# Making the second half's x in pieces, and five W2 blocks instead of eleven beside gate and up

### What is the reference?

```python
x = x + xattn(layernorm(x), ctx, ctx, ...)       # x, ctx: (16, 128, 1024) float32, 8 heads
x = x + ffn(layernorm(x), w1, s1, w2, s2, w3, s3)

def dequant_q40(w, s, out_features, in_features):
    msb = w >> 4
    lsb = (w & 15 ^ 8) - 8
    g = jnp.concatenate([msb, lsb], axis=1).reshape(-1, 64)
    return (g.astype(s.dtype) * s[:, None]).reshape(out_features, in_features)

def ffn(x, w1, s1, w2, s2, w3, s3):              # dim 1024, hidden 2752
    W1, W3 = dequant_q40(w1, s1, 2752, 1024), dequant_q40(w3, s3, 2752, 1024)
    W2 = dequant_q40(w2, s2, 1024, 2752)
    a = jnp.einsum('bsd,hd->bsh', x, W1)
    b = jnp.einsum('bsd,hd->bsh', x, W3)
    return jnp.einsum('bsh,dh->bsd', jax.nn.silu(a) * b, W2)
```

### What was edited?

The W2 blocks beside gate and up become five in steps 23 to 41, one at every fourth step, and one each in steps 42 and 43 (EARLY = 7). The other fifteen follow in down, two in three items (BLOCK_AT). The second half's x takes phases 0 to 6 instead of 0 to 5: GpSimd's combine is cut in two, and the normalising, the rounding and the transposes of parts a to d are spread singly over the steps. Before the x pieces of phases 3 to 5 GpSimd waits until VectorE has combined the next step's w (w_combined).

```diff
--- before.py
+++ after.py
@@ -316,19 +316,21 @@
 
 
 
+        EARLY = 7
+
         def blocks_of(n):
 
             found = [(n + 2, m) for m in range(1 if is_end(n + 2) else 2) if n + 2 < NS]
-            if n > NT and n < NS - 2 and n % 2:
-                found.insert(1, (n - NT) // 2)
+            if n > NT and n < NS - 2 and (n - NT) % 4 == 3:
+                found.insert(1, (n - NT) // 4)
             if n >= NS - 2:
-                found = [n - NS + 2 + DUOS - 1]
+                found = [n - NS + EARLY]
             return found
 
         stream = [(0, 0), (0, 1), (1, 0), (1, 1)]
         for n in range(NS):
             stream += blocks_of(n)
-        stream += range(DUOS + 1, 2 * DUOS)
+        stream += range(EARLY, 2 * DUOS)
         place_of = {block_name: g for g, block_name in enumerate(stream)}
 
         loads, seen = [], [0, 0]
@@ -395,12 +397,16 @@
             return quads[d][:, t, j, :]
 
 
+        BLOCK_AT = {3 * i // 2: name for i, name in enumerate(range(EARLY, 2 * DUOS))}
+
+
+
 
         PAIR_AT = (0, 5, 10, 15)
 
         def x_work(n):
 
-            return [(NP + r, n - at) for r, at in enumerate(PAIR_AT) if 0 <= n - at <= 5 and n < NT]
+            return [(NP + r, n - at) for r, at in enumerate(PAIR_AT) if 0 <= n - at <= 6 and n < NT]
 
 
         PART_OF = {SECOND: (0, 0), THIRD: (1, 0), SEVENTH: (1, 1), FOURTH: (0, 1)}
@@ -543,16 +549,18 @@
                     turn_w(name)
                     if n == 0 and at == 0:
                         keep_residual(B - 1)
+                    for p, phase in x_work(n):
+                        if at == 0 and phase in (5, 6):
+                            turn_x(p, "bd"[phase - 5])
                 if 1 <= n < NS - 1:
                     store_h(n - 1)
                 if n >= NT and n % 2 == 0:
                     load_first((n - NT) // 2)
-                for p, at in x_work(n):
-                    if at in (4, 5):
-                        for part in ("ab", "cd")[at - 4]:
-                            turn_x(p, part)
-                for p, at in x_work(n):
-                    if at == 0:
+                for p, phase in x_work(n):
+                    if phase in (4, 5):
+                        turn_x(p, "ac"[phase - 4])
+                for p, phase in x_work(n):
+                    if phase == 0:
                         load_pair(p)
 
             load_x(0)
@@ -612,14 +620,19 @@
 
             for n in range(NS):
                 load_tiles(n)
-            for name in range(DUOS + 1, 2 * DUOS):
+            for name in range(EARLY, 2 * DUOS):
                 load_sc(name)
                 turn_w(name)
-            store_h(NS - 2)
-            store_h(NS - 1)
+                if name == DUOS - 1:
+                    store_h(NS - 2)
+                    store_h(NS - 1)
+                if name == 2 * DUOS - 3:
+                    for u in range(UNITS):
+                        load_acc(SECOND, u)
             for s in PART_OF:
-                for u in range(UNITS):
-                    load_acc(s, u)
+                if s != SECOND:
+                    for u in range(UNITS):
+                        load_acc(s, u)
                 for u in range(UNITS):
                     store(s, u)
             for u in range(UNITS):
@@ -657,12 +670,14 @@
                     r = rinv[:, hf * HH:(hf + 1) * HH].unsqueeze(2).to_broadcast([P, HH, LH])
                     nc.gpsimd.tensor_tensor(p, p, r, ALU.mult).then_inc(s_prob, 1)
 
-            def combine_x(p):
-
-                pool.wait_ge(s_x2, 2 * p + 2)
-                after(pool, s_xlo["d"], p)
-                nc.gpsimd.tensor_tensor(x_block(p, 4), half_of(p, 1, 0), half_of(p, 0, 0), ALU.subtract).then_inc(s_t, 1)
-                nc.gpsimd.tensor_tensor(x_block(p, 5), half_of(p, 1, 1), half_of(p, 1, 0), ALU.subtract).then_inc(s_t, 1)
+            def combine_x(p, late):
+
+                if not late:
+                    pool.wait_ge(s_x2, 2 * p + 2)
+                    after(pool, s_xlo["d"], p)
+                    nc.gpsimd.tensor_tensor(x_block(p, 4), half_of(p, 1, 0), half_of(p, 0, 0), ALU.subtract).then_inc(s_t, 1)
+                    nc.gpsimd.tensor_tensor(x_block(p, 5), half_of(p, 1, 1), half_of(p, 1, 0), ALU.subtract).then_inc(s_t, 1)
+                    return
                 pool.wait_ge(s_t, 4 * p + 2)
                 nc.gpsimd.tensor_tensor(x_block(p, 6), half_of(p, 1, 1), x_block(p, 4), ALU.subtract).then_inc(s_t, 1)
                 pool.wait_ge(s_t, 4 * p + 3)
@@ -718,26 +733,37 @@
                     last = nc.gpsimd.tensor_tensor(h[:, 1, tok], t_raw[:, q % 3, tok], h[:, 0, tok], ALU.subtract)
                 last.then_inc(s_lo["t"], 1)
 
+            def w_combined(n):
+
+                if is_end(n):
+                    pool.wait_ge(s_wy, n + 1)
+                else:
+                    pool.wait_ge(s_wz, whole(n))
+
             def step(n):
-                for p, at in x_work(n):
-                    if at == 3:
-                        rstd_2(2 * p)
-                        rstd_2(2 * p + 1)
                 if n > 0:
                     w_low(n, "y0")
+                for p, phase in x_work(n):
+                    if phase in (2, 3):
+                        rstd_2(2 * p + phase - 2)
                 if n + 1 < NS:
                     w_low(n + 1, "x")
-                for p, at in x_work(n):
-                    if at in (4, 5):
-                        for part in ("ab", "cd")[at - 4]:
-                            x_low(p, part)
+                for p, phase in x_work(n):
+                    if phase in (3, 4, 5):
+                        w_combined(n + 1)
+                    if phase == 3:
+                        combine_x(p, late=False)
+                    if phase in (4, 5):
+                        x_low(p, "ac"[phase - 4])
                 if n + 1 < NS:
                     w_low(n + 1, "y1")
                 if n + 1 < NS and not is_end(n + 1):
                     w_low(n + 1, "z")
-                for p, at in x_work(n):
-                    if at == 3:
-                        combine_x(p)
+                for p, phase in x_work(n):
+                    if phase == 3:
+                        combine_x(p, late=True)
+                    if phase in (4, 5):
+                        x_low(p, "bd"[phase - 4])
                 if 1 <= n < NS - 1:
                     h_sums(n - 1)
 
@@ -754,7 +780,8 @@
                 for pair, part in x_parts(b):
                     x_low(pair, part)
                 if b - 1 in NORM_AT:
-                    combine_x(NORM_AT[b - 1])
+                    combine_x(NORM_AT[b - 1], late=False)
+                    combine_x(NORM_AT[b - 1], late=True)
                 if b == 14:
                     w_low(0, "x")
                     w_low(0, "y1")
@@ -964,12 +991,11 @@
                 else:
                     w_high(n, "y0")
                 load_sc(names[0])
-                for p, at in x_work(n):
-                    if at == 3:
-                        norm_2(2 * p)
-                        norm_2(2 * p + 1)
-                    if at in (4, 5):
-                        for part in ("ab", "cd")[at - 4]:
+                for p, phase in x_work(n):
+                    if phase in (2, 3):
+                        norm_2(2 * p + phase - 2)
+                    if phase in (4, 5):
+                        for part in ("ab", "c")[phase - 4]:
                             x_high(p, part)
                 if n == NS - 1:
                     for q in range(2):
@@ -989,6 +1015,9 @@
                         silu_end(n, t)
                 else:
                     silu_0(n)
+                for p, phase in x_work(n):
+                    if phase == 5:
+                        x_high(p, "d")
                 if n + 2 < NS:
                     if len(names) == 2 and n != NS - 3:
                         load_sc(names[1])
@@ -1728,12 +1757,14 @@
             for n in range(NS):
                 step(n)
             w2_low(0)
+            unpack(place_of[EARLY])
             for q in range(ITEMS):
                 s, j = divmod(q, DUOS)
-                if q % 2 == 0 and q < 2 * DUOS:
-                    if q // 2 + 1 < DUOS:
-                        unpack(place_of[DUOS + q // 2 + 1])
-                    scale_2(DUOS + q // 2)
+                if q in BLOCK_AT:
+                    name = BLOCK_AT[q]
+                    if name + 1 < 2 * DUOS:
+                        unpack(place_of[name + 1])
+                    scale_2(name)
 
                 if 0 <= q + 2 - SIXTH * DUOS < DUOS:
                     combine_2(q + 2 - SIXTH * DUOS)
```

### What does the profiler show before the change?

How to read it: one execution, slowest core, us unless ns; L and a number is a source line. 1 busy time by engine, 2 the same in 40 slices (tenths; PEclk the granted TensorE clock), 3 DMA queues, 4 the chain that set the end, 5 groups by cost and what they waited for, 6 DMA issues and landing times. The chain is left out here.

```text
span 1510.4 us, 19963 instructions
## 1 busy us (share of the span) xinstructions
PE 1403.9 (93%) x6873; PEld 701.2 (46%) x6873; DVE 1142.0 (76%) x1731; ACT 513.6 (34%) x860; POOL 838.8 (56%) x701
## 2 busy tenths in 40 slices
PE   9999889889889799979999999999889989999998
PEld 8888744334334344434444444444334434444443
DVE  6897669778777778678888888898566696256766
ACT  5777633323223223222222222222224322322222
POOL 2577554745646547446655556666255555555554
PEclk9999999999999899999999999999999999999999
DMA  7579966695785785988777878886668853326783
GB/s 206 138 205 186 242 159 152 136 191 141 122 191 140 105 195 126 144 163 195 179 179 178 174 186 197 190 193 169 186 151 217 257 195 100 110 98 209 264 305 141
DMA packets 344002, 264.86 MB, mean 175 GB/s; under 512 B 277890, under 2 KB 290910, under 8 KB 343902
## 3 DMA queue, kind: packets, MB, share of 16 engines
q1 hardware_dynamic: 311918, 160.02, 46.5%
q10 hardware_dynamic: 31984, 103.57, 24.2%
HBM read 174.40 MB, written 46.14 MB: 146 GB/s over the span
## 5 line engine op out<-in xcount | busy, mean ns | idle before, releaser
L693 POOL TENSOR_TENSOR w<-wf,w 128x512 f16<-128x512 f32 x302 | 381.3, 1287 | 333.5 <-ACT w L881 333.5
L718 POOL TENSOR_TENSOR xT_a<-hbuf,xT_a 128x512 f16<-128x512 f32 x154 | 218.8, 1441 | 206.1 <-ACT xT_a L928 206.1
L881 ACT ACTIVATE w<-wf 128x512 f16<-128x512 f32 (+2 forms) x174 | 160.9, 941 | 450.9 <-PE bank L1143 338.7
L1141 PE MATMUL bank<-xT_a,w 128*128 128x512 f16 x604 | 235.3, 390 | 37.1 <-ACT tmp L941 27.3
L1141 PE MATMUL bank<-hbuf,w 128*128 128x512 f16 x604 | 232.8, 385 | 32.4 <-DVE tmp L1506 19.5
L1251 PE MATMUL bank<-xT_a 128*128 128x512 f16 x616 | 235.3, 382 | 17.6 <-DVE xT_a L1487 12.1
L1421 DVE SCALAR_TENSOR_TENSOR wf<-turned,sc 128x512 f32<-128x512 int16 x172 | 205.2, 1232 | 41.7 <-POOL w L693 19.2
L1143 PE MATMUL bank<-xT_a,w 128*128 128x512 f16 x604 | 235.2, 389 | 0.0
L1142 PE MATMUL bank<-xT_a,w 128*128 128x512 f16 x604 | 235.0, 389 | 0.0
L1252 PE MATMUL bank<-xT_a 128*128 128x512 f16 x616 | 235.0, 381 | 0.0
L1253 PE MATMUL bank<-xT_a 128*128 128x512 f16 x616 | 235.0, 381 | 0.0
(11 more groups left out here) (144 smaller groups left out, 1950.7 us busy)
## 6 DMA issues: line engine op xcount, KB each, us to landing
hbuf<-h_a ACTq DMA_DIRECT2D x44, 512.0 KB, 4.6
raw<-in_L_ffn_w_dram SPq DMA_DIRECT2D x84, 256.0 KB, 4.1
sc<-s1T ACTq DMA_DIRECT2D x84, 256.0 KB, 4.2
sc<-s3T ACTq DMA_DIRECT2D x84, 256.0 KB, 4.3
hbuf<-h_t ACTq DMA_DIRECT2D x33, 512.0 KB, 4.5
h_a<-hbuf SPq DMA_DIRECT2D x22, 512.0 KB, 3.7
h_b<-hbuf SPq DMA_DIRECT2D x22, 512.0 KB, 4.6
hbuf<-h_b ACTq DMA_DIRECT2D x22, 512.0 KB, 3.3
```

The costliest lines, as they stand in the source:

```text
L693: last = nc.gpsimd.tensor_tensor(w[:, j, 1, :], wf_part(part)[:, j], w[:, j, 0, :], ALU.subtract)
L718: last = nc.gpsimd.tensor_tensor(h[:, 1, tok], t_raw[:, q % 3, tok], h[:, 0, tok], ALU.subtract)
L881: nc.scalar.activation(w_part(n, part)[:, :, 0, :], wf_part(part), ACT.Copy).then_inc(s_hi[part], 1)
L1141: nc.tensor.matmul(dst, w_hi, x_hi, start=start, stop=False, skip_group_check=more)
```

### What were the times without the change?

| | |
|---|---|
| median of 3 runs | 1519.37 us (1515.19 to 1528.49) |
| profiled execution, its span | 1512.24 us, 1510.4 us |
| TensorE matmul busy | 1403.9 us (93%) |
| VectorE, GpSimd, ScalarE busy | 1142.0 us (76%), 838.8 us (56%), 513.6 us (34%) |
| mean granted TensorE clock | 0.976 |
| DMA | 264.86 MB, queue of SyncE and ScalarE 46.5% and 24.2% of the 16 engines' span |
| gate and up (copies of product 1) | 195 to 1061 us |

### What was predicted before the run?

TensorE sets the pace of gate and up, losing time at x pairs and W2 blocks; in down VectorE's work just fits. 1519 - 25 (x) - 17 (W2 blocks) + 7 (new waits in down) = 1484 us, range 1462 to 1506.

### Faster or slower?

The edit saved 3.4% of the run time.

| | before | after |
|---|---|---|
| median of 4 runs | 1517.28 us (1515.17 to 1528.49) | 1467.60 us (1464.93 to 1472.89) |
| ratio, 95% interval | | 0.966 (0.961 to 0.972) |
| profiled execution, its span | 1512.24 us, 1510.4 us | 1472.89 us, 1471.1 us |
| mean granted TensorE clock | 0.976 | 0.980 |
| copy of product 1 of step 0 to that of step 22 | 467.1 us | 437.3 us |

The kernel is faster by 3.4%, 50 us by the medians. The two traces differ by 39.3 us only: the profiled execution before was its fastest, the one after its slowest. By stage they give 29.8 us for the first half of gate and up, 17.2 us for the second and take 8.5 us back in down (0.8 us lie ahead).

What follows compares the result with a forecast made beforehand.

Steps and rivals of the forecast that it cites:

- 25 us from four pairs: First half of gate and up: four pairs of x lose 8 us each instead of 14, giving 25 us back.
- GpSimd's new wait: First half: part of the loss stays, as GpSimd now also waits for VectorE's combines; no size of its own.
- The prediction's own mechanism: First half: GpSimd's and SyncE's blocks of x work ahead of w's are about halved when cut; 25 us back.
- Five W2 blocks fewer in steps 23 to 41: Second half of gate and up: some 3.5 us lost per W2 block, five of ten blocks leave, 17 us back.
- 7 us of new waits: Down: four more blocks scaled there just fit; a late transpose would show at once, so 7 us are added.
- the prediction's main line: Down: two blocks and three items take VectorE 14.6 us against TensorE's 15.5 us, so it just fits.
- its rival: Down: denser blocks overload VectorE and queues, 1.5 us wait at 22 items, x gives nothing; 1536 us, slower 0.07.

### Why was the prediction right, and which steps of it missed?

**The main cause.** The kernel went from 1517.28 to 1467.60 us (ratio 0.966, interval 0.961 to 0.972) mostly because the second half's x, made during the first half of gate and up, disturbs the work on w less. With the x part of the change alone the kernel took 1480.28 us (ratio 0.974); with the W2 part alone 1508.85 us (0.989). Two things make the gain within x. GpSimd waits until VectorE has combined the next step's w before it rounds x: that wait put alone into the kernel before gave 1485.84 us, a ratio of 0.981, and took 29.0 us off the first half. And GpSimd's and SyncE's work on x is cut into pieces: with the pieces and without the wait the first half was 19.5 us shorter. VectorE's combines took 1.47 to 1.64 us each beside GpSimd's roundings and take 0.69 us without them. ScalarE's copy of product 1, which TensorE waits for (28.8 us in nine times before, 14.0 us in five after), stands behind them.

This is what the Trainium skill states in "SBUF — State Buffer", "Who interferes with whom": a VectorE instruction with two SBUF inputs contends with a GpSimd instruction that reads SBUF. The traces agree: the combine with two SBUF inputs went from 0.69 to about 1.5 us, while VectorE's next instruction, an addition (L1515) that reads PSUM and one SBUF tensor, took 0.68 us with a GpSimd operation beside it.

**The first half: right in place and near in size, with the wait on the wrong side.** The prediction expected 25 us from four pairs, 14 us lost by each becoming 8, because GpSimd's runs of 5.5 and 6.0 us and SyncE's transposes would be cut in half. Against steps of 18.2 us, the four steps from phase 3 on of each of the first three pairs lost 12.9, 15.2 and 14.3 us before and lose 7.8, 8.1 and 4.4 us after. The stage gave 29.8 us in the trace of the whole change and 36.3 us in that of the x part alone; the x part alone gives 40 us by its ratio. The step that failed is the one that counted GpSimd's new wait among the costs. The wait is a gain: without it the kernel took 1483.39 us (ratio 0.973) and this stage 447.6 us, with it 1467.60 us (0.966) and 437.3 us, and by itself it brings the old 467.1 us down to 438.1 us. The durations that show it (0.69 against 1.5 us for one instruction on one shape) were in the trace before; the mean of its lines, 0.86 to 1.00 us in the first half and 0.69 us in the second, gives it away as well.

**The pieces.** The prediction's own mechanism exists. With the pieces and no wait, the steps of 23.3 us, one in each pair, became 19.1 us, and the stage gave 19.5 us of the 25 us expected. With the wait and no pieces the same steps became 19.9 us. Wait and pieces overlap (29.0 and 19.5 us alone, 30 to 36 us together); with the pieces alone two combines of four were still long in such a step, so the pieces too shorten the stretch in which the engines meet. Which of the two is worth more is not shown: TensorE's idle time in the stage fell from 44.1 us to 32.2 us with the wait alone and to 33.3 us with the pieces alone, and the rest of both gains is the granted clock, 0.95 before, 1.00 with the wait alone, 0.98 with the pieces alone. Why the clock was higher in the one than in the other stays open; the same x code had 0.97 in one execution and 0.99 in another. Putting x's transposes back where they stood in SyncE's queue, with all else changed, left 1473.32 us (ratio 0.968): not the main part. Steps of 20.9 to 25.3 us remain in the phases that follow. In one of them, at 410 us, a transpose of w was issued after two of x, held SyncE's queue for 9.12 us, and VectorE waited 9.6 us for scales and transposed weights.

**The second half: right.** Five W2 blocks fewer in steps 23 to 41 were to give 17 us, 3.5 us for each. The trace shows 17.2 us, and the kernel with the W2 part alone 16.3 us. TensorE waits five times where it waited ten for add_t3, an addition that VectorE makes behind the W2 block. A step with a block took 20.6 to 22.4 us before, but for the last with 19.5; a step without one takes 18.3 us.

**Down: right in size, in part wrong in kind.** 7 us of new waits were expected from fifteen blocks at two in three items; down and the end took 458.4 instead of 449.9 us, and 455.8 us with the W2 part alone. The stage before and then after, in the columns of busy time by engine:

```profile
1060.54:1510.44 449.90, 428.35 (x1954) 190.01 (x1951) 285.22 (x320) 130.41 (x170) 229.34 (x162) 0.99 0.59 186
```

```profile
1012.69:1471.06 458.37, 431.39 (x1954) 191.07 (x1951) 292.58 (x360) 130.42 (x170) 226.47 (x162) 0.98 0.64 195
```

Of the 8.5 us, 5.4 are idle time of TensorE, and 3.0 are its longer matmul time at the lower granted clock. VectorE carries the denser blocks, as the prediction's main line had it and its rival did not: from 1072 to 1152 us, in the midst of them, each 20 us hold 94 or 95 matmuls. The new waits stand at three places. Ahead of the first item TensorE waits 6.0 us where it waited 4.7: VectorE now scales a W2 block there before the low part that TensorE needs, and no transpose is late. At the other two, late transposes stand in front. VectorE's waits from 1035 to 1180 us after the change:

```profile
DVE hbuf L1492 <- DMA turned<-nat: 7.7, 1, 7.7
DVE xT_a L1492 <- DMA turned<-nat: 5.3, 1, 5.3
```

After the one of 5.3 us, on the first blocks of down, TensorE waits 6.0 us; a wait of 4.8 us stood near that place before. After the one of 7.7 us it waits 5.8 us. That one comes where SyncE now loads the sums ahead of the last two blocks; that this order makes it is argued from the queue and wasn't tried.

**The sum.** 25 + 17 - 7 = 35 us were forecast, 50 us came by the medians and 39 us between the two traces. The range of 1462 to 1506 us held, by its lower end, and with some luck: the x part gives 40 us by its ratio where 25 us stood in the sum. Between the two traces 4 us more came than forecast, nearly all of them in the first half. The other 10 us are the distance of the traces from the medians: the profiled execution before was 5 us below its median, the one after 5 us above, and their stages are not on record.

### What carries over to other kernels?

When two elementwise engines share a stretch, compare one instruction's duration, same line and shape, with and without the neighbour beside it; a mean that differs between two stages of one kernel is the sign of it. A wait that keeps the engine with slack (GpSimd, 56% busy) out of the few microseconds in which the critical one does its two-input work can be worth as much as cutting its work into pieces: here 2% of the kernel for one wait. Work moved to a stage where its sum fits still pays for its latency: look for the first and the last of its transfers.

### What did the hardware show unexpectedly?

VectorE's float32 combine of 128 x 512 from two SBUF tensors took 0.69 us alone and 1.47 to 1.64 us beside GpSimd's roundings of the same shape, which took 1.57 us instead of 1.14 us. In gate and up of the kernel before, all 136 combines (L1439 to L1445) with no GpSimd operation beside them took 0.68 or 0.69 us, and the 20 that lay wholly beside one took 1.47 to 1.64 us; 37 additions of the same shape with one input in PSUM (L1501), all wholly beside a GpSimd operation, took 0.69 us. Both engines lose, so the overlap gained little: four of each took 6.3 us side by side, and one after the other they need 2.8 + 4.6 = 7.4 us, of which only the 2.8 us lay in TensorE's way.

The change leaves the larger part of this overlap as it was. The scaling of w ahead of the combines (L1421, L1450 after) also reads two SBUF tensors. In gate and up it took 0.67 to 0.69 us with no GpSimd operation beside it, and up to 1.65 us with one for all of its time or a part. The latter held for 130 of 168 before and holds for 136 of 168 after, 88 of which took over 1.4 us. The whole line after the change (ns, least, median and most):

```profile
L1450 DVE SCALAR_TENSOR_TENSOR wf<-turned,sc x172: 673/1457/1652, 173.5 to 998.7; 128x512 f32<-128x512 int16 x172
```

In a step without x and W2 blocks TensorE keeps its pace of 18.2 us all the same. No kernel here tried to take this overlap away.
